# A recommender tower on one core: products of the last half as soon as its rows are there, two other halves through the layers beside its way through memory, tables subtracted within their pair

## The chip, the core and the metric

The kernel runs on one core of a Trainium2 chip. Its engines are named as the profile names them: PE (TensorE; its weight loads are PEld), DVE (VectorE), ACT (ScalarE), POOL (GpSimd) and SP (SyncE, which only starts transfers). The metric is the device time of one execution in microseconds.

## What is computed

For 2048 samples, 26 embedding rows of 128 numbers are looked up in 26 tables (one of 125000 rows, nine of 12500, four of 1250, twelve of 1000). With the sample's dense row that makes 27 vectors. All products of two different vectors (26 with the dense row, 325 among the tables' rows) and twice the dense row go through three layers:

```
sd = einsum('bfd,bd->bf', e, dense)
ss = einsum('bfd,bgd->bfg', e, e);  pairs = ss[:, iu, ju]
h = concatenate([dense, sd, pairs, dense], axis=1)
h = maximum(h @ W_top1 + b_top1, 0)      # 607 -> 512
h = maximum(h @ W_top2 + b_top2, 0)      # 512 -> 256
y = h @ W_top3                           # 256 -> 1
```

## The kernel before

The 2048 samples go in 8 chunks m of 256, each in two halves q of 128. Everything is fp32; a matmul of fp32 is two passes in the profile. Each engine runs its own program in the order in which the code is written, and waits on semaphores; no scheduler stands behind it.

*Vectors.* For 17 tables POOL gathers a half's rows, one table a gather (L275), in five groups t of four, four, four, four and one table; the dense row is in the fifth group. PE transposes a group into one of two PSUM banks psT (`transposes`, L672), and ACT copies it into `vec` (`copy_transposes`, L452). The other nine tables, of 1000 rows each, lie in SBUF as an upper part `table_hi` and a remainder `table_lo`. DVE compares ids with row numbers into one-hot columns (`onehots`, L598), four operations a group c for a pair of tables, four groups a pair, in a ring of four groups; PE multiplies them with both parts of the table (`look_up`, L649), and ACT copies the result into `vec`.

*Setup.* For each of the nine tables ACT rounds the loaded table to `table_hi`, then copies that into PSUM (in banks that later hold products), and DVE subtracts it from the loaded table (`upper`, `split` L576). The nine tables are taken in five pairs; PE looks up chunk 0 pair by pair, and its look-up of a pair waits for both remainders.

*Products.* For each group of four samples PE makes four small matmuls of a sample's 27 vectors with 26 of them, each into a strip of 32 partitions of psG (`products_of`, L700); a half is four pieces of 32 matmuls. ACT copies two pieces at a time into `gram`. Transfers store `gram` to memory in four strips (`store_blocks`, L226) and load it back in another layout, 351 rows of products in three tiles t of 117, two transfers a tile (`load_blocks`, L241).

*Layers.* `mlp(m, u, h, q)`: h = 0 and 1 are the two halves of layer 1 (L726 dense, L730 products), h = 2 is layer 2 (L737), h = 3 layer 3 (L742); ACT makes the activations and starts the output.

*Order.* In step m PE looks up and transposes chunk m+1, makes chunk m's products and runs chunk m-1's layers between them. Chunks 0 to 5 go through memory whole; chunks 6 and 7 by halves. The program of `last_step` is: PE makes the products of (7, 0) with the layers of (6, 0) between the pieces; then it takes the five groups of (7, 1), transposed one by one, with the four parts of the layers of (6, 1) between them; then the products of (7, 1); then all layers of (7, 0) and of (7, 1). ACT and DVE share the copies of (7, 1)'s transposes. SP starts stores and loads of (6, 1), then of (7, 0), then its share of (7, 1): two strips, two of six loads. ACT starts the other two strips and four loads.

Of the kernel before, what the change touches and what calls it, by code (L numbers as in the profile page):

```python
# [6 lines left out]
SMALL = 9  # L7
# [27 lines left out]
def dlrm_tower(nc: bass.Bass, dense, ids, small_ids, tables, w_pairs, w_top1, b_top1, w_top2, b_top2, w_top3, out):  # L35
# [8 lines left out]
    ALU = mybir.AluOpType  # L44
# [9 lines left out]
    P = 128  # L54
# [62 lines left out]
    with ctx:  # L117
# [6 lines left out]
        def sem(name):  # L124
# [35 lines left out]

        psT = [pb(f"psT{i}", [P, 512]) for i in range(BANKS)]
# [3 lines left out]
        psG = [two_psG[:, i, :] for i in range(2)]  # L165
        psM = [two_psM[:, i, :, :] for i in range(2)]
# [12 lines left out]
        upper_ready = sem("upper_ready")  # L179
# [21 lines left out]
        last_copied = sem("last_copied")  # L201
        half_stored = [sem(f"half_stored{i}") for i in range(2 * Q)]
        half_loaded = [sem(f"half_loaded{i}") for i in range(2 * Q)]
        half_y_stored = [sem(f"half_y_stored{i}") for i in range(2 * Q)]

# [40 lines left out]
        SP_BLOCKS = [(0, 0), (1, 0)]  # L246
        ACT_BLOCKS = [b for b in ALL_BLOCKS if b not in SP_BLOCKS]
# [46 lines left out]
        def _(sp):  # L294
# [155 lines left out]
        def _(act):  # L450
# [22 lines left out]
            def mlp(m, h, q=None):  # L473
# [6 lines left out]
                if h < 2:  # L480
                    if h == 1 and q is not None and m > WHOLE:

                        act.wait_ge(half_y_stored[half(m - 1, q)], 16)
                    elif h == 1 and not (isinstance(m, int) and m == 0):
# [36 lines left out]
            def last_step(m, u):  # L521
# [5 lines left out]
                for t in range(NT):  # L527
                    if t % 2 == 0:
                        copy_transposes(m, u, 1, t)
                    if t < MLP_FILLS:  # L530
                        mlp(m - 1, t, 1)
                for g in range(BATCHES):
                    batch(m, u, 1, g)

                act.wait_ge(gram_copied, BATCHES * Q * (m + 1))
                store_blocks(act, m, u, 1, range(S // 2, S), half_stored[half(m, 1)])
                for q in range(Q):
                    for h in range(MLP_FILLS):
                        if q == 0 and h == 2:
# [285 lines left out]
```

## Time and profile before

| | us |
|---|---|
| median of 3 runs (386.88 to 390.6) | 386.92 |
| the profiled execution's own time | 389.39 |
| its span, first to last instruction | 387.6 |
| PE busy (matmuls) | 339.3 |
| POOL busy | 259.6 |
| DVE busy | 194.2 |
| ACT busy | 193.7 |

The span is divided by the chain of waits: from the last instruction back to what released each one. A row of the chain is a start, a duration and an engine with its line; "issue" is time in which the engine waited for nothing that the profile shows. Rows of the timeline give the engine, line, operation, tiles written and read, and in brackets the idle time before and what ended it. SPq and ACTq rows are the issuing of transfers, not the transfers.

### The profile page before, as it was taken

What the parts mean: (1) busy time and instruction counts of PE and PEld (TensorE: products, weight loads), DVE (VectorE), ACT (ScalarE), POOL (GpSimd) and SP (SyncE); (2) the same over time, 40 slices, a digit from 0 to 9 for tenths busy, and PEclk for the clock granted to TensorE, in tenths of its full rate; (3) what the DMA queues carried; (4) which work ended last, traced back from release to release, by engine and by line L of the source; (5) the groups of instructions that cost most, each with busy time, mean ns of one, the idle gap of its engine ahead of it and who ended that gap; (6) DMA issues with size and microseconds to landing.
All of it is one profiled execution on the core that took longest, in us unless ns stands there. A gap on an engine that the chain in (4) does not pass through costs nothing.

```text
span 387.6 us, 14163 instructions
## 1 busy us (share of the span) xinstructions
PE 339.3 (88%) x6056; PEld 306.1 (79%) x6056; DVE 194.2 (50%) x589; ACT 193.7 (50%) x235; POOL 259.6 (67%) x280
## 2 busy tenths in 40 slices
PE   0456689799899998999899999999999999898767
PEld 0456678799788887989788998889888999787656
DVE  1678689559811785248713873196416852002000
ACT  1687425476614664366615664456355554534211
POOL 6777777777777777777777777777777777730000
PEclk9988699899989999999999999999999999999888
DMA  5999857445672258525542456245533552242120
GB/s 136 241 229 244 175 127 170 98 101 140 127 130 69 75 134 137 112 69 143 137 119 71 114 146 138 71 102 145 137 76 80 130 125 64 65 87 50 29 39 2
DMA packets 58562, 44.43 MB, mean 115 GB/s; under 512 B 37123, under 2 KB 52419, under 8 KB 58504
## 3 DMA queue, kind: packets, MB, share of 16 engines
q1 hardware_dynamic: 48172, 25.46, 31.3%
q0 software_dynamic: 8704, 17.84, 17.4%
q8 instruction: 48, 0.79, 0.8%
q10 hardware_dynamic: 1628, 0.26, 0.4%
q14 instruction: 10, 0.08, 0.1%
HBM read 37.78 MB, written 5.76 MB: 112 GB/s over the span
## 4 chain that ended last, share of the span: by engine, by line
PE 61%; DMA 17%; SPq 9%; issue 5%; ACT 4%; DVE 2%; ACTq 1%; POOL 1%
PE psL L649 26%; PE psM L730 10%; PE psG L700 8%; DMA pairs<-products 7%; DMA products<-gram 7%; PE psM L737 6%; PE psT L672 5%; SPq L226 4%; SPq L241 4%; PE psM L726 4%; DMA rows<-in_tbl,index 2%; ACT vec L452 2%; PE psM L742 1%; ACT gram L452 1%; DVE onehot L598 1%
## 5 line engine op out<-in xcount | busy, mean ns | idle before, releaser
L275 POOL DMA_INDIRECT rows<-in_tbl,index x272 | 258.5, 950 | 83.6 <-issue 79.5
L598 DVE TENSOR_SCALAR onehot<-wanted,row_of 125x256 fp32r<-125x256 int32 x576 | 180.8, 384 | 136.8 <-PE psL L649 128.0
L649 PE MATMUL psL<-onehot,table_hi 125*128 125x256 f32 x576 | 154.2, 303 | 12.7 <-issue 7.1
L649 PE MATMUL psL<-onehot,table_lo 125*128 125x256 f32 x576 | 146.5, 290 | 0.0
L649 PEld LDWEIGHTS psL<-onehot,table_hi 125*128 125x128 f32 x576 | 114.6, 199 | 15.6 <-issue 7.4
L649 PEld LDWEIGHTS psL<-onehot,table_lo 125*128 125x128 f32 x576 | 114.6, 199 | 0.4 <-issue 0.4
L452 ACT ACTIVATE vec<-psT 128x512 f32<-128x512 f32 (+1 forms) x78 | 87.7, 1124 | 41.2 <-PE psT L672 41.1
L452 ACT ACTIVATE vec<-psL 128x512 f32<-128x512 f32 (+1 forms) x40 | 44.4, 1109 | 46.9 <-PE psL L649 45.2
L700 PEld LDWEIGHTS psG<-vec 128*27 128x27 f32 x4096 | 46.0, 104 | 23.3 <-issue 18.2
L700 PE MATMUL psG<-vec 128*27 128x26 f32 x4096 | 55.1, 192 | 7.4 <-issue 5.6
L672 PE MATMUL psT<-ident,rows 128*128 128x128 f32 x288 | 45.2, 274 | 15.0 <-DMA rows<-in_tbl,index 15.0
L672 PEld LDWEIGHTS psT<-ident,rows 128*128 128x128 f32 x288 | 33.8, 141 | 15.4 <-issue 15.4
L730 PE MATMUL psM<-pairs,w1p 117*128 117x256 f32 (+3 forms) x192 | 43.0, 360 | 0.0
L730 PEld LDWEIGHTS psM<-pairs,w1p 117*128 117x128 f32 (+1 forms) x192 | 34.1, 194 | 4.3
L452 ACT ACTIVATE gram<-psG 123x416 f32<-123x416 f32 x32 | 30.6, 956 | 12.3 <-PE psG L700 11.6
L487 ACT ACTIVATE hid<-psM 128x512 f32<-128x512 f32 (+1 forms) x20 | 10.2, 512 | 50.4 <-PE psM L730 50.4
L737 PE MATMUL psM<-hid,w 128*128 128x256 f32 (+1 forms) x160 | 30.1, 339 | 0.1
L726 PE MATMUL psM<-dense_t,w1d 128*128 128x256 f32 (+1 forms) x80 | 23.4, 378 | 7.3 <-DMA pairs<-products 6.5
L737 PEld LDWEIGHTS psM<-hid,w 128*128 128x128 f32 x160 | 25.4, 191 | 2.6 <-ACT hid L487 0.4
L726 PEld LDWEIGHTS psM<-dense_t,w1d 128*128 128x128 f32 x80 | 14.7, 213 | 10.2 <-DMA pairs<-products 5.9
L489 ACT ACTIVATE hid<-psM,b 128x256 f32<-128x256 f32 (+1 forms) x10 | 4.3, 432 | 18.4 <-PE psM L737 14.7
L452 ACT ACTIVATE table_hi<-vec 125x1024 fp32r<-125x1024 f32 x6 | 6.4, 1064 | 12.5 <-DMA vec<-in_tbl 12.5
(28 smaller groups left out, 74.9 us busy)
## 6 DMA issues: line engine op xcount, KB each, us to landing
wanted<-in_small_ids SPq DMA_DIRECT2D x32, 256.0 KB, 6.6
rows<-in_tbl,index POOLq DMA_INDIRECT x272, 2.5
products<-gram SPq DMA_DIRECT2D x24, 175.5 KB
vec<-in_tbl SPq DMA_DIRECT2D x6, 448.0 KB
pairs<-products SPq DMA_DIRECT2D x18, 104.0 KB
products<-gram SPq DMA_DIRECT2D x14, 87.8 KB
rows<-in_r_dense_features SPq DMA_DIRECT2D x16, 64.0 KB
wanted<-in_small_ids SPq DMA_DIRECT2D x8, 128.0 KB
```

Of the source, the lines that this page charges most:

```text
L226: eng.dma_start(mine[:, :, s, :], gram[u][STRIP * s:STRIP * s + V, :, groups]).then_inc(done, 16)
L241: eng.dma_start(to[r:r + sequences * n, t, samples], part).then_inc(done, 16)
L275: pool.indirect_dma_start(out=rows[q][:, v * D:(v + 1) * D], out_offset=None, in_=tables[GATHERED[v]], in_offset=bass.IndirectOffsetOnAxis ...
L452: return act.activation(o, i, ACT.Copy)
L487: act.activation(hid1[:, 2 * h:2 * h + 2, samples], psM[h][:, :, samples], ACT.Relu).then_inc(mlp_copied, 1)
L598: last = dve.tensor_scalar(onehot[:, c % RING, k, f, :], wanted[0:KP, slot, f, :], row_of[0:KP, o:o + 1], None, ALU.is_equal)
L649: last = pe.matmul(psL[bank][:, f * CHUNK:(f + 1) * CHUNK], part[:, 2 * pair + f, o * D:(o + 1) * D], onehot[:, c % RING, k, f, :], start= ...
L672: last = pe.transpose(psT[bank][:, v % 4 * P:(v % 4 + 1) * P], rows[q][:, v * D:(v + 1) * D], ident[:, :])
L700: last = pe.matmul(psG[g][STRIP * s:STRIP * s + V, n * W:(n + 1) * W], vec[u][:, at:at + V], vec[u][:, at:at + W], start=True, stop=True)
L726: pe.matmul(to, w1d[:, j * P:(j + 1) * P], dense_t[u][:, :, groups], start=True, stop=False)
L730: last = pe.matmul(to, w1p[0:end, t, j * P:(j + 1) * P], mine[0:end, t, samples], start=False, stop=t == KT - 1)
L737: last = pe.matmul(psM[0][:, j, samples], w2[:, t, j * P:(j + 1) * P], hid1[:, t, samples], start=t == 0, stop=t == J1 - 1)
```

## The change

In the setup ACT no longer copies `table_hi` to PSUM; DVE subtracts `table_hi` in SBUF from the loaded table. DVE makes two of a pair's four one-hot groups, then the pair's two subtractions, then the other two groups. DVE clears the two banks of products once, at its start.

In the last step PE transposes group h of (7, 1) behind part h of (6, 0)'s layers, then the fifth group; DVE makes all copies of them, the dense part too. Then come half of layer 1 of (6, 1), the products of (7, 1) in one block (pieces in four banks, copied piece by piece by DVE), the rest of layer 1 of (6, 1), and layer 1 of (7, 0). Layers 2 and 3 take (7, 0) and (6, 1) together, 256 columns. Of (7, 1)'s layer 1 the dense part is put in front of that, and its tiles follow behind it, each with its own semaphore. Activations of this part are shared by ACT and DVE. The stores and loads of (7, 0) and of (7, 1) are both split over SP and ACT, two strips and three loads each.

```diff
-        two_psG = pb("psG", [P, 2, 512])
-        two_psM = pb("psM", [P, 2, 2, CHUNK])
...
-        upper_parts = [two_psG[:, :, :].rearrange("p i n -> p (i n)"),
-                       two_psM[:, :, :, :].rearrange("p i k n -> p (i k n)")]
+        psG = [pb(f"psG{i}", [P, 512]) for i in range(2)]
+        psM = [pb(f"psM{i}", [P, 2, CHUNK]) for i in range(2)]
...
+        SP_LAST = [(0, 0), (1, 0), (2, 1)]
+        ACT_LAST = [(0, 1), (1, 1), (2, 0)]
...
+        def store_last(eng, m, u, strips):
+            eng.wait_ge(last_gram, PIECES)
+            store_blocks(eng, m, u, 1, strips, half_stored[half(m, 1)])
+        def load_last(eng, m, which):
+            eng.wait_ge(half_stored[half(m, 1)], 16 * STORES)
...
+            for block in which:
+                load_blocks(eng, m, 1, [block], tile_loaded[block[0]])
...
             def last_step(m, u):
                 store_half(m - 1, 1 - u, 1, range(S))
                 load_half(m - 1, 1, ALL_BLOCKS)
-                store_half(m, u, 0, range(S))
-                load_half(m, 0, ALL_BLOCKS)
-                store_half(m, u, 1, range(S // 2))
-                load_half(m, 1, SP_BLOCKS)
+                store_half(m, u, 0, range(S // 2))
+                load_half(m, 0, SP_LAST)
+                store_last(sp, m, u, range(S // 2))
+                load_last(sp, m, SP_LAST)
...
-                for t in range(NT):
-                    if t % 2 == 0:
-                        copy_transposes(m, u, 1, t)
-                    if t < MLP_FILLS:
-                        mlp(m - 1, t, 1)
-                for g in range(BATCHES):
-                    batch(m, u, 1, g)
-                act.wait_ge(gram_copied, BATCHES * Q * (m + 1))
-                store_blocks(act, m, u, 1, range(S // 2, S), half_stored[half(m, 1)])
-                for q in range(Q):
-                    for h in range(MLP_FILLS):
-                        if q == 0 and h == 2:
-                            act.wait_ge(half_stored[half(m, 1)], 16 * STORES)
...
-                            load_blocks(act, m, 1, ACT_BLOCKS, half_loaded[half(m, 1)])
-                        mlp(m, h, q)
+                act.wait_ge(gram_copied, BATCHES * (Q * m + 1))
+                store_blocks(act, m, u, 0, range(S // 2, S), half_stored[half(m, 0)])
+                act.wait_ge(half_stored[half(m, 0)], 16 * STORES)
...
+                load_blocks(act, m, 0, ACT_LAST, half_loaded[half(m, 0)])
+                store_last(act, m, u, range(S // 2, S))
+                act.wait_ge(last_full, 3)
+                act.activation(hid1[:, 0:2, :], psM[0][:, :, :], ACT.Relu).then_inc(last_act, 1)
+                load_last(act, m, ACT_LAST)
...
             def upper(i):
                 act.wait_ge(staged_ready[i % STAGES], 32 * (i // STAGES + 1))
                 copy(table_hi[:, i, :], staged[i % STAGES][0:KP, :]).then_inc(hi_ready, 1)
-                act.wait_ge(hi_ready, i + 1)
...
-                copy(upper_parts[i % 2][0:KP, :], table_hi[:, i, :].bitcast(fp32)).then_inc(upper_ready, 1)
...
-                dve.wait_ge(upper_ready, i + 1)
-                dve.tensor_tensor(table_lo[:, i, :], staged[i % STAGES][0:KP, :], upper_parts[i % 2][0:KP, :],
+                dve.wait_ge(hi_ready, i + 1)
+                dve.tensor_tensor(table_lo[:, i, :], staged[i % STAGES][0:KP, :], table_hi[:, i, :].bitcast(fp32),
                                   ALU.subtract).then_inc(lo_ready, 1)
...
+            for i in range(2):
+                clear = dve.memset(psG[i][:, :], 0.0)
+            clear.then_inc(products_clear, 1)
             dve.wait_ge(constants_ready, 2)
             for pair in range(NPAIRS):
-                onehots(0, pair, range(0, RING))
+                onehots(0, pair, range(0, CS // 2))
                 for i in range(2 * pair, min(2 * pair + 2, SMALL)):
                     split(i)
-                onehots(0, pair, range(RING, CS))
+                onehots(0, pair, range(CS // 2, CS))
...
-                for t in range(1, NT, 2):
-                    vs = TGROUPS[t]
+                for t, vs in enumerate(TGROUPS):
...
                     dve.wait_ge(t_full, t_fill(m, 1, t) + 1)
-                    dve.tensor_copy(places(u, 1, vs[0], len(vs)),
-                                    psT[t_fill(m, 1, t) % BANKS][:, 0:len(vs) * P].rearrange("d (v b) -> d v b", b=P))\
+                    dve.tensor_copy(places(u, 1, vs[0], len(vs)), bank[:, 0:len(vs) * P].rearrange("d (v b) -> d v b", b=P))\
                         .then_inc(last_copied, 1)
...
+                for piece in range(PIECES):
...
+                    dve.wait_ge(last_products, piece + 1)
+                    dve.tensor_copy(gram[u][0:USED, :, at:at + LAST_PIECE].rearrange("a b n -> a n b"),
+                                    last_bank(piece)[0:USED, 0:LAST_PIECE * W].rearrange("a (n b) -> a n b", n=LAST_PIECE))\
+                        .then_inc(last_gram, 1)
+                dve.wait_ge(last_full, 4)
...
+                dve.tensor_scalar(hid1[:, 2:4, :], psM[1][:, :, :], 0.0, None, ALU.max).then_inc(last_dve, 1)
...
+                    dve.wait_ge(last_full, 5 + j)
+                    dve.tensor_scalar(last_hid2[:, j, :], psG[j][:, 0:CHUNK], b2[:, j:j + 1], 0.0, ALU.add, ALU.max)\
+                        .then_inc(last_dve, 1)
...
+            def last_products_of(m, u, piece):
+                if piece == 0:
+                    pe.wait_ge(last_copied, LAST_COPIES)
+                if piece < 2:
+                    pe.wait_ge(gram_copied, BATCHES * Q * m + piece + 1)
+                for n in range(LAST_PIECE):
+                    last = four_products(last_bank(piece), u, 1, piece * LAST_PIECE + n, n)
+                last.then_inc(last_products, 1)
             def last_step(m, u):
                 for h in range(MLP_FILLS):
                     products_of(m, u, 0, h)
                     mlp(m - 1, 1 - u, h, 0)
-                for t in range(NT):
-                    transposes(m, u, 1, t)
-                    if t < MLP_FILLS:
-                        mlp(m - 1, 1 - u, t, 1)
+                    transposes(m, u, 1, h)
+                transposes(m, u, 1, NT - 1)
...
+                layer1(m - 1, 1 - u, 0, 1).then_inc(last_full, 1)
                 for piece in range(PIECES):
-                    products_of(m, u, 1, piece)
-                for n, v, q in ((m, u, 0), (m, u, 1)):
-                    for h in range(MLP_FILLS):
-                        mlp(n, v, h, q)
+                    last_products_of(m, u, piece)
...
+                layer1(m - 1, 1 - u, 1, 1).then_inc(last_full, 1)
+                for h in range(2):
+                    layer1(m, u, h, 0).then_inc(last_full, 1)
+                first = [psT[j // 2][:, j % 2 * P:(j % 2 + 1) * P] for j in range(J1)]
+                for j in range(J1):
+                    pe.matmul(first[j], w1d[:, j * P:(j + 1) * P], dense_t[u][:, :, SUBGROUPS:],
+                              start=j % 2 == 0, stop=False, skip_group_check=True)
...
+                pe.wait_ge(last_gram, PIECES)
+                pe.wait_ge(last_act, 1)
+                layer2(0, both, psG[0][:, both], range(0, 2))
+                pe.wait_ge(last_dve, 1)
+                layer2(0, both, psG[0][:, both], range(2, J1)).then_inc(last_full, 1)
+                layer2(1, both, psG[1][:, both], range(J1)).then_inc(last_full, 1)
+                pe.wait_ge(last_dve, 3)
+                layer3(both, last_hid2, psL[0][0:1, both]).then_inc(last_full, 1)
...
+                for t in range(KT):
+                    pe.wait_ge(tile_loaded[t], 32)
...
+                    for j in range(J1):
+                        last = pe.matmul(first[j], w1p[0:end, t, j * P:(j + 1) * P], last_pairs[0:end, t, second],
+                                         start=False, stop=t == KT - 1, skip_group_check=True)
...
+                pe.wait_ge(last_act, 2)
...
+                    layer2(j, second, psM[j][:, 0, second], range(0, 2))
+                pe.wait_ge(last_dve, 5)
...
+                    layer2(j, second, psM[j][:, 0, second], range(2, J1)).then_inc(last_full, 1)
+                pe.wait_ge(last_act, 3)
+                pe.wait_ge(last_dve, 6)
+                layer3(second, last_hid2, psL[1][0:1, 0:P]).then_inc(last_full, 1)

```

DVE's instructions at its start, in the setup, before (names: tile written, then tiles read; psG and psM are PSUM):

```order
L598 TENSOR_SCALAR onehot<-wanted,row_of 125x256 x16
L576 TENSOR_TENSOR table_lo<-vec,psG 125x1024
L576 TENSOR_TENSOR table_lo<-vec,psM 125x1024
L598 TENSOR_SCALAR onehot<-wanted,row_of 125x256 x16
L576 TENSOR_TENSOR table_lo<-vec,psG 125x1024
```

And of the change, at the same place:

```order
L631 MEMSET psG 128x512 x2
L626 TENSOR_SCALAR onehot<-wanted,row_of 125x256 x8
L604 TENSOR_TENSOR table_lo<-vec,table_hi 125x1024 x2
L626 TENSOR_SCALAR onehot<-wanted,row_of 125x256 x16
L604 TENSOR_TENSOR table_lo<-vec,table_hi 125x1024 x2
```

The 16 one-hots between two subtractions are now the second half of one pair and the first half of the next. PE's instructions in the last step, before, from the last piece of (7, 0)'s products:

```order
L700 MATMUL psG<-vec 27x26 x32
L742 MATMUL psM<-hid,w 1x128 x2
L672 MATMUL psT<-ident,rows 128x128 x4
L726 MATMUL psM<-dense_t,w1d 128x128
L730 MATMUL psM<-pairs,w1p 128x128 x3
L726 MATMUL psM<-dense_t,w1d 128x128
L730 MATMUL psM<-pairs,w1p 128x128 x3
L672 MATMUL psT<-ident,rows 128x128 x4
```

And of the change, from the same piece to the products of (7, 1) (psG and psL hold them):

```order
L740 MATMUL psG<-vec 27x26 x32
L800 MATMUL psM<-hid,w 1x128 x2
L732 MATMUL psT<-ident,rows 128x128 x6
L782 MATMUL psM<-dense_t,w1d 128x128
L786 MATMUL psM<-pairs,w1p 128x128 x3
L782 MATMUL psM<-dense_t,w1d 128x128
L786 MATMUL psM<-pairs,w1p 128x128 x3
L740 MATMUL psG<-vec 27x26 x64
L740 MATMUL psL<-vec 27x26 x64
```

The transposes of (7, 1) no longer alternate with the layers of (6, 1), and only half of that layer 1 is ahead of the products. ACT's transfers in the last step, in the change, in front of its last activations:

```order
L233 DMA products<-gram 702x1x32 [waits gram_copied]
L233 DMA products<-gram 702x1x32
L248 DMA rows<-products 13x128 [waits last_ones_ready,half_stored2]
L248 DMA rows<-products 13x128
L248 DMA rows<-products 104x1x128
L233 DMA products<-gram 702x1x32 [waits last_gram]
L233 DMA products<-gram 702x1x32
L566 ACTIVATE hid<-psM 128x512 [waits last_full]
L248 DMA rows<-products 13x128 [waits last_ones_ready,half_stored3]
```

The first two and the three loads behind them, of (7, 0), were SP's alone; the last half's store stands behind them on both queues.

## Rows read from the trace of the kernel before

**Rows 1.** Chain of waits, 300 to 388 us: start us, duration us, what

```profile
347.25 2.34 DMA pairs<-products
...
350.12 0.67 PE psM L730 x6
350.79 0.22 PE psM L726 x2
...
361.13 2.29 issue
...
365.91 5.14 DMA products<-gram
...
372.64 3.10 DMA rows<-products
```

**Rows 2.** Timeline, ACT's queue at the end: start, duration, what, idle time before

```profile
364.91 2.37 ACTq L226 DMA_DIRECT2D products<-gram  x2
...
386.00 0.24 ACTq L497 DMA_DIRECT2D out<-hid  x1
```

**Rows 3.** The page's groups: busy us, mean ns, idle before, its releaser

```profile
L275 POOL DMA_INDIRECT rows<-in_tbl,index x272 | 258.5, 950 | 83.6 <-issue 79.5
```

**Rows 4.** Timeline of POOL: last gather of (7, 0)'s first group; last gather of all

```profile
305.04 1.07 POOL L275 DMA_INDIRECT rows<-in_tbl,index  x1 [0.30 <-issue]
...
342.83 0.94 POOL L275 DMA_INDIRECT rows<-in_tbl,index  x1 [0.30 <-issue]
```

**Rows 5.** DMA issues, 320 to 388 us: what, count, median us from issue to landing

```profile
rows<-in_tbl,index POOLq DMA_INDIRECT x19, 2.5
```

**Rows 6.** Timeline of PE and DVE in chunk 7: transposes, a piece of products, a copy

```profile
314.05 0.60 PE L672 MATMUL psT<-ident,rows 128*128 128x128 f32 x4
...
338.42 0.73 PE L700 MATMUL psG<-vec 128*27 128x26 f32 x64 [1.21 <-ACT vec L452]
...
352.16 1.17 DVE L623 COPY vec<-psT 128x512 f32<-128x512 f32 x1 [14.55 <-PE psT L672]
```

**Rows 7.** Chain of waits, setup

```profile
23.38 2.27 DVE table_lo L576 x2
...
25.69 5.57 PE psL L649 x32
...
35.20 5.56 PE psL L649 x32
...
44.47 6.51 PE psL L649 x32
...
54.96 2.35 PE psL L649 x16
```

**Rows 8.** Timeline, setup: DVE and ACT

```profile
19.52 3.86 DVE L598 TENSOR_SCALAR onehot<-wanted,row_of 125x256 fp32r<-125x256 int32 x12 [0.41 <-PE psL L649]
...
19.79 1.06 ACT L452 ACTIVATE table_hi<-vec 125x1024 fp32r<-125x1024 f32 x1 [0.52 <-DMA vec<-in_tbl]
...
41.74 1.07 ACT L452 ACTIVATE table_hi<-hid 125x1024 fp32r<-125x1024 f32 x1
...
52.67 0.69 DVE L610 TENSOR_TENSOR w1d<-vec 128x512 f32<-128x512 f32 x1
```

**Rows 9.** Stretches: length, busy PE, PEld, DVE, ACT, POOL, PEclk, DMA share, GB/s

```profile
374.30:381.10 6.80, 6.00 (x29) 5.45 (x28) 0.00 (x0) 0.77 (x2) 0.00 (x0) 0.50 0.03 9
```

**Rows 10.** DMA queues, 359 to 364 us: packets, MB, share of 16 engines

```profile
q8 instruction: 1, 0.02, 1.6%
```

**Rows 11.** Chain of waits, 300 to 388 us: layers 2 and 3 and an activation

```profile
328.34 3.46 PE psM L737 x16
...
354.35 1.80 PE psM L737 x16
...
384.27 0.37 ACT hid L489
...
384.95 0.61 PE psM L742 x4
```

More of the change, by code:

```diff
@@ L480, in mlp @@
                 if h < 2:
[L481 to L484 removed]
+                    if h == 1 and not (isinstance(m, int) and m == 0):
                         act.wait_ge(y_stored, 16 * m)
@@ L673, in transposes, with four_products @@
                 last.then_inc(t_full, 1)
+            def four_products(bank, u, q, i, n):
+                for s in range(S):
+                    at = (q * P + i * S + s) * V
+                    last = pe.matmul(bank[STRIP * s:STRIP * s + V, n * W:(n + 1) * W],
+                                     vec[u][:, at:at + V], vec[u][:, at:at + W], start=True, stop=True)
+                return last
             def products_of(m, u, q, piece):
@@ L719, in mlp @@
                         pe.wait_ge(half_loaded[half(m, q)], 16 * LOADS)
-                if h < 2 and mlp_fill(m, q) > 0:
-                    pe.wait_ge(mlp_copied, mlp_fill(m, q) - 1 + h)
-                if h < 2:
-                    for j in range(2 * h, 2 * h + 2):
-                        to = psM[h][:, j % 2, samples]
-                        pe.matmul(to, w1d[:, j * P:(j + 1) * P], dense_t[u][:, :, groups], start=True, stop=False)
-                        for t in range(KT):
-                            end = KR + 1 if t == 0 else KR
-                            last = pe.matmul(to, w1p[0:end, t, j * P:(j + 1) * P], mine[0:end, t, samples],
-                                             start=False, stop=t == KT - 1)
@@ L732, in mlp @@
-                if h == 2:
-                    for j in range(J2):
-                        for t in range(J1):
-                            if j == 0 and t % 2 == 0:
-                                pe.wait_ge(mlp_copied, mlp_fill(m, q) + t // 2 + 1)
-                            last = pe.matmul(psM[0][:, j, samples], w2[:, t, j * P:(j + 1) * P], hid1[:, t, samples],
-                                             start=t == 0, stop=t == J1 - 1)
+                for j in range(2 * h, 2 * h + 2):
+                    to = psM[h][:, j % 2, samples]
+                    pe.matmul(to, w1d[:, j * P:(j + 1) * P], dense_t[u][:, :, groups], start=True, stop=False)
+                    for t in range(KT):
+                        end = KR + 1 if t == 0 else KR
+                        last = pe.matmul(to, w1p[0:end, t, j * P:(j + 1) * P], mine[0:end, t, samples],
+                                         start=False, stop=t == KT - 1)
@@ new lines, in layer1, with layer2, layer3 @@
+                return last
+            def layer2(j, samples, to, ts):
+                for t in ts:
+                    last = pe.matmul(to, w2[:, t, j * P:(j + 1) * P], hid1[:, t, samples],
+                                     start=t == 0, stop=t == J1 - 1)
+                return last
+            def layer3(samples, of, to):
+                for t in range(J2):
+                    last = pe.matmul(to, w3[:, t:t + 1], of[:, t, samples], start=t == 0, stop=t == J2 - 1)
+                return last
@@ new lines, in last_step @@
+                layer2(1, both, psG[1][:, both], range(J1)).then_inc(last_full, 1)
+                pe.wait_ge(last_dve, 3)
+                layer3(both, last_hid2, psL[0][0:1, both]).then_inc(last_full, 1)
+                second = slice(P, CHUNK)
+                for t in range(KT):
+                    pe.wait_ge(tile_loaded[t], 32)
+                    end = KR + 1 if t == 0 else KR
+                    for j in range(J1):
+                        last = pe.matmul(first[j], w1p[0:end, t, j * P:(j + 1) * P], last_pairs[0:end, t, second],
+                                         start=False, stop=t == KT - 1, skip_group_check=True)
+                        if t == KT - 1 and j % 2 == 1:
+                            last.then_inc(last_full, 1)
```

99 lines of the change are left out of this document (71 added, 28 removed).

## The prediction

> **What bounds the kernel now.** Read the chain of waits first, from its end. It shows three regimes. In the setup, up to 54.96 us, TensorE (PE) and VectorE (DVE) take turns: the chain goes from DVE's two subtractions to 32 look-up matmuls of PE and back, at 25.69, 35.20 and 44.47 us [rows 7]. From there to about 337 us it is PE work almost without a break. Then comes a serial end: a half's products go to memory and back, a small network runs, and the next half's products wait behind it in PE's order. The last half's store leaves at 364.9, its loads land at 375.74 (the row's 372.64 plus 3.10), and PE then needs until 387.6 [rows 1, 2].
>
> The second thing to see is an engine that the chain hardly names. GpSimd (POOL) starts 272 gathers; each is 0.95 us, and 79.5 of its 83.6 us of idle time are the fixed gap between two of them [rows 3]. So it runs at 1.25 us a gather from the first microseconds to the last one at 342.83 [rows 4], whatever PE does. A gather lands 2.5 us after its issue [rows 5]. Nothing that starts earlier in PE can pull the rows of the last half in front of 342.83 + 2.5 = 345.3. This is a floor for the first half of the change.
>
> **Setup: subtracting between the half groups.** Before, DVE makes all 16 one-hot operations of a pair of tables, then both subtractions, and only then may PE start; the ring of one-hots is as long as a pair, so DVE cannot run ahead while PE reads. After, 8 one-hots stand before the subtractions and 8 behind them. Prices: 12 one-hots took 3.86 us, so 0.32 each [rows 8]; two subtractions 2.27 us [rows 7]. Pair 1: DVE's first 8 one-hots end at about 20.8 (19.52 plus four of the 12), the table that the second subtraction needs is in its upper form at 20.85 [rows 8], so PE may start at 20.85 + 2.27 = 23.1 instead of 25.69. From here DVE has 16 x 0.32 + 2.27 = 7.4 us a pair without a wait for PE's end: PE starts pair 2 at 30.5, pair 3 at 37.9, pair 4 (one table) at about 43. Before, the starts were 9.3 to 9.5 us apart [rows 7].
>
> The subtraction's second operand moves from PSUM to SBUF. No row shows that form at 1024 elements; the nearest is the sum of two SBUF tiles, 0.69 us for 512 [rows 8], thus at most 1.4 for 1024; below, nothing suggests under 1.0. I keep 1.13. ScalarE (ACT) loses nine copies of about 1 us, hidden then and now. The two added clears of PSUM lie in DVE's first idle microseconds, before ids have landed.
>
> How early the main part starts depends on PE's clock. 32 look-ups took 5.57 us, and 6.51 us in the slowest pair [rows 7]; under 7.4, so DVE stays the pace. Pair 4 ends at 45 if PE is fast, and at 48.2 if the last 48 matmuls take the slowest pair's 0.2 us each. ACT took up the last table at 41.74 without a recorded wait [rows 8], which makes 45.7 the latest by that path. So the main part starts 6.8 to 10 us before 54.96.
>
> **What of it arrives.** The rows of chunk 7's first half, first group, were asked for at 305.04 and landed at 307.5 [rows 4, 5]; PE transposed them at 314.05 [rows 6]. That is the least slack of PE behind POOL; it is 6.5 us. An earlier PE stops there. I carry **6.5 us** of the 6.8 to 10 into the last chunk; if that one gather lands late, 4.
>
> **The end.** Call (6,1) the second half of chunk 6, and so on. The first products of (7,0) move from 338.42 [rows 6] to 331.9.
> - The groups of (7,1) are now transposed between the networks of (6,0). The last group's gather lands at 345.3, so its two transposes end at 345.7. DVE, which takes all these copies now, needs 1.17 us for 512 elements [rows 6]: 0.67 for this group and 0.34 for its dense part, done at 346.9.
> - PE first runs half of layer 1 for (6,1). Its loads landed at 349.59 [rows 1], now 343.1: no wait. Cost 2 x (0.22 + 0.67) = 1.8 us [rows 1]: 347.5.
> - The products of (7,1): four pieces of 0.63 (the next instruction after 0.73, less overlap [rows 6]), 2.5 us. Before, the same 128 products stopped for 2.29 us with nothing to wait for [rows 1], while a transfer of the instruction queue ran [rows 10]. They still stand in one block, so I keep it: 352.3.
> - DVE's copy of the last piece, 208 elements at 1.17/512 each, 0.5: **352.9** against 364.9 before.
> - Memory: store 364.91 to 371.05, loads to 375.74 [rows 1], 6.1 and 4.7 us. The last half is spread over SP and ACT as before; loads now three and three instead of two and four, which I cost at nothing gained. Loads land at **363.7**. Queued ahead on both queues are the stores and loads of (7,0); their products end at about 341 (331.9, plus four pieces, three layers of 1.8, three transposes), ACT's copy and the output of (6,0) take it to 344.3, then 6.1 + 4.7: landed at 355.1, issued by about 352.5. So they just don't hold the last store; a microsecond later they would.
> - Beside it PE runs the other half of layer 1 for (6,1) to 354.1, waits for (7,0) until 355.1, then 3.6 us of layer 1, 0.9 for the four dense parts, 3.46 for layer 2 on 256 columns [rows 11], 0.35 for DVE's bias step, 0.9 for layer 3 (an estimate from 0.61 for 128 [rows 11]): **364.3**. Path and memory end almost together.
> - Then only (7,1) is left: 12 products with loaded pairs, 24 passes of 0.11, 2.6; the first activation starts 0.4 before their end; activations 0.4 each, layer 2 1.8, layer 3 0.61 [rows 11]; a copy 0.4; output as before, 386.00 to 387.6 [rows 2], 1.6. Sum 7.4, against 11.9 before, where PE was at its lower clock: **371.7**.
>
> The profiled execution spans 387.6 and its own time is 389.39; the median of the runs is 386.92. I take the difference of spans, 15.9 us, from the median: **371.0 us**.
>
> **A rule against a row.** The row first: 2.29 us of PE idle inside the block of products, ended by nothing but an instruction transfer [rows 1, 10]. The Trainium skill, page "Runtime: NRT & Kernel Launch", section "Instruction fetch mechanics", says that fetching runs ahead by itself and that crossing a block boundary is mostly hidden. By the row the sum is 371.0; by that rule the gap would not come back and the sum would be 368.7. The row decides; the other case is a rival below.
>
> **Rivals.**
> 1. *The setup's gain doesn't reach the end* (gathers land late at 305, or PE's slow clock stretches pairs 3 and 4). With no gain at all, the loads of (6,1) are back at 349.6, (7,0) is back 6.5 us later, and each later step with it: 378 of span, 377.3. For it: pieces of the setup at the lower clock. Against: DVE's 7.4 us a pair hides a slow PE. 0.14.
> 2. *The last network runs at PE's lower clock.* Between 374.30 and 381.10 the granted clock was 0.50, the 1.2 GHz level, after PE had been idle waiting for loads [rows 9]. If PE idles before the last tiles again, 2.6 + 1.8 + 0.6 double: +5, 376. Against: the other two halves now fill that wait. The Trainium skill, "TensorE: Matmul & The Clock Gate", section "What's actually happening", says that the slower clock is the default and activity lifts it; the trace agrees (0.50 behind idle time). 0.14.
> 3. *No instruction gap.* The next instructions are there in time, and the block of products runs through: 371.0 less 2.29, 368.7. For it: where blocks start against the kernel's instructions has moved, and single pieces in the main part ran without a gap (0.73 [rows 6]). Against: the block is as long as before. 0.13.
> 4. *Slower than before.* PE's lower clock from 345.7 on. All its work from there, 20 us at full rate (1.8 + 2.5 + 1.8 + 3.6 + 0.9 + 3.5 + 0.9 + 2.6 + 1.8 + 0.6), lies in series now, so it would be 40, and 391 results. It decides only if the clock stays down for over 16 of these 20 us. Before, the longest such stretch at the end was 6.8 us [rows 9]. 0.04.
>
> **How the numbers follow.** The forecast has 0.55; its own range is 369 to 374 (slack 4 instead of 6.5 adds 1.5 to 2.5 us, a faster last load takes 2 away). The range over all cases, 366 to 378, takes in rivals 1 to 3, both ends of the setup and of the slack. Faster by over 1%: the forecast and rivals 1 to 3, 0.96 less a little for causes not seen, 0.95. Rival 4 and the unseen share the rest: 0.02 within 1% (what a measurement of this kernel can just tell from no change), 0.03 slower.
>
> **What would show it.** Right: pair starts about 7.4 us apart and look-ups of chunk 1 before 48.3; PE waiting for gathers near 307; last gather still at 343; the products of (7,1) ending near 352 with an idle gap of 2 us in them; the last loads landing near 364 with PE busy until then; under 8 us behind them. Wrong: POOL's gathers issued earlier or later than now; the last store waiting for (7,0)'s loads; PE idle before the last tiles, or a clock of 0.50 behind them.

## The result, and the profile after

| | before | after |
|---|---|---|
| median of 20 runs, us | 388.4 (383.67 to 394.18) | 382.71 (378.09 to 387.41) |
| the profiled execution's own time, us | 389.39 | 385.89 |
| its span, us | 387.6 | 382.9 |
| its last gather, issued at | 342.83 | 345.65 |

The ratio to before is 0.9856, 95% interval 0.9825 to 0.9887: about 1.4% faster. 371.0 was forecast and the range ended at 378. The profiled execution of after is 3.2 us above its median, that of before 1.0 above, so a difference of a few microseconds between two traces says nothing by itself.

The setup came as forecast. Chain of waits of after, the ends of the pairs' subtractions (answers to [rows 7]):

```profile
22.07 1.21 DVE table_lo L604
...
29.32 1.21 DVE table_lo L604
...
36.58 1.21 DVE table_lo L604
...
41.48 1.19 DVE table_lo L604
...
45.89 2.37 PE psL L712 x16
...
54.45 2.64 issue
```

PE may start the pairs at 23.28, 30.53, 37.79 and 42.67, and the main part (the look-ups of chunk 1 and all behind them) begins at 45.89, 9.1 us before 54.96. But GpSimd paid for it. Timelines of POOL, then of DVE, in the same stretch:

```profile
20.89 0.94 POOL L304 DMA_INDIRECT rows<-in_tbl,index  x1 [0.30 <-issue]
22.14 1.96 POOL L304 DMA_INDIRECT rows<-in_tbl,index  x1 [0.30 <-issue]
24.40 0.94 POOL L304 DMA_INDIRECT rows<-in_tbl,index  x1 [0.31 <-issue]
...
29.39 1.96 POOL L304 DMA_INDIRECT rows<-in_tbl,index  x1 [0.30 <-issue]
...
36.65 1.96 POOL L304 DMA_INDIRECT rows<-in_tbl,index  x1 [0.30 <-issue]
```

```profile
20.88 2.40 DVE L604 TENSOR_TENSOR table_lo<-vec,table_hi 125x1024 fp32r<-125x1024 f32 x2
...
28.13 2.40 DVE L604 TENSOR_TENSOR table_lo<-vec,table_hi 125x1024 fp32r<-125x1024 f32 x2
...
35.39 2.40 DVE L604 TENSOR_TENSOR table_lo<-gram,table_hi 125x1024 fp32r<-125x1024 f32 x2
```

The gather that begins 0.07 us into a pair's second subtraction takes 1.96 us instead of 0.95, and ends 0.82 us behind the subtraction's end (24.10 and 23.28). The gather that begins together with the first one (20.89 and 20.88) takes 0.94. By these rows it counts which of the two has begun when the other one comes. These three gathers are the chief part of the 2.8 us by which the last gather now comes later. The trace of before already had such a gather, beside the sum of two SBUF tiles at 52.67 from which the forecast took its price [rows 8]; it, too, ends 0.81 us behind that sum:

```profile
52.75 1.42 POOL L275 DMA_INDIRECT rows<-in_tbl,index  x1 [0.30 <-issue]
```

Then the lead melts. First transposes of the fifth group of (m, 0) on PE's timelines, us (names of experiments follow below; "both" is no_pairs_gather_less; tail_only has the setup of before):

| m | before | after | tail_only | psum_split | gather_less | no_pairs | both |
|---|---|---|---|---|---|---|---|
| 0 | 50.8 | 41.7 | 48.6 | 43.8 | 43.4 | 42.9 | 44.9 |
| 1 | 87.4 | 80.3 | 81.3 | 81.3 | 83.7 | 81.0 | 80.2 |
| 2 | 131.2 | 125.6 | 125.2 | 123.5 | 125.8 | 122.3 | 119.8 |
| 4 | 215.1 | 213.2 | 207.9 | 209.2 | 210.1 | 205.5 | 199.4 |
| 6 | 296.5 | 298.4 | 292.6 | 295.9 | 295.3 | 290.9 | 281.6 |
| 7 | 336.8 | 338.4 | 332.3 | 335.7 | 335.0 | 331.9 | 321.7 |
| last gather | 342.8 | 345.7 | 343.3 | 342.9 | 327.7 | 342.8 | 325.2 |

Of 9.1 us after has 5.6 left at chunk 2 and none at chunk 6. Each column is one execution: tail_only, with the setup and the main part of before, is 4.5 us ahead of before at chunk 7. So gaps of that size between columns can't be given to an edit; that the lead is worth nothing is carried by the medians below. PE's waits in its main part, 46 to 338 us (us in total, times, longest):

```profile
PE psM L782 <- DMA pairs<-products: 6.1, 4, 2.3
PE psT L732 <- DMA rows<-in_tbl,index: 3.2, 2, 2.9
PE psL L712 <- issue: 2.6, 1, 2.6
PE psG L740 <- issue: 2.5, 5, 0.9
```

Before, from 55 to 337 us, it was 5.5 us for pairs, 2.3 of issue and nothing for gathers. The longest new wait, in the chain of after:

```profile
88.85 6.13 DMA rows<-in_tbl,index
...
95.03 1.11 PE psT L732 x4
```

A gather issued at 88.85 landed 6.13 us later; the forecast had 2.5 [rows 5]. Three stretches behind such stops (the columns are those of [rows 9]), and a fourth near the end:

```profile
94.50:101.30 6.80, 6.27 (x88) 5.89 (x89) 1.87 (x6) 2.09 (x3) 5.12 (x6) 0.50 0.86 163
190.10:193.50 3.40, 3.40 (x10) 2.69 (x9) 0.00 (x0) 0.00 (x0) 2.49 (x4) 0.50 0.90 157
275.40:278.80 3.40, 3.40 (x10) 2.72 (x9) 0.00 (x0) 0.00 (x0) 2.59 (x3) 0.50 0.92 143
360.75:367.55 6.80, 5.90 (x29) 5.60 (x28) 0.00 (x0) 0.60 (x1) 0.00 (x0) 0.50 0.43 69
```

The granted clock was 0.50, the 1.2 GHz level, behind the 2.9 us wait for rows, behind two waits for pairs (1.4 us to 189.08, 2.2 us to 274.52), and behind the stop that ends at 359.11 (among the products of (7,1), shown below). After the first two or three chunks the lead is lost in such pieces.

The end. Chain of waits of after, from the first products of (7,0):

```profile
339.99 0.74 PE psG L740 x51
...
351.70 0.95 ACTq L233
...
352.69 5.38 DMA products<-gram
...
359.55 3.07 DMA rows<-products
...
362.66 0.80 PE psM L782 x2
363.46 1.28 PE psM L786 x6
...
369.73 3.47 PE psG L793 x16
...
374.79 2.88 PE psT L888 x24
...
377.69 2.07 PE psM L793 x16
```

The chain runs through the way of (7,0) through memory; the last half's tiles start right behind layer 3 of the others, with their loads already there. From the fifth group's transposes of (7,0) to the end it is 44.5 us, against 50.8 before: 6.3 us gained there, more than the 4.7 us between the two spans.

### The profile page after: what moved, and what is told of

It reads as the page before. It is cut to its first block, busy times and chain, and to the rows that moved or that the text cites. A ratio compares the mean times of both kernels' runs of the same rounds, so it can differ in the third digit from the quotient of the medians.

```text
span 382.9 us, 14105 instructions
## 1 busy us (share of the span) xinstructions
PE 335.6 (88%) x6036; PEld 301.1 (79%) x6036; DVE 205.1 (54%) x606; ACT 175.5 (46%) x208; POOL 262.3 (68%) x280
## 4 chain that ended last, share of the span: by engine, by line
PE 58%; DMA 16%; SPq 10%; DVE 6%; issue 5%; ACT 3%; POOL 1%; ACTq 1%
PE psL L712 20%; PE psM L786 11%; PE psG L740 8%; PE psM L793 6%; DMA pairs<-products 6%; PE psT L732 5%; DMA products<-gram 4%; DVE onehot L626 4%; SPq L233 4%; PE psM L782 4%; DMA rows<-in_tbl,index 4%; SPq L248 4%; DVE table_lo L604 2%; ACT gram L487 1%; POOL rows L304 1%
## 5 line engine op out<-in xcount | busy, mean ns | idle before, releaser
L304 POOL DMA_INDIRECT rows<-in_tbl,index x272 | 261.2, 960 | 83.8 <-issue 79.9
L626 DVE TENSOR_SCALAR onehot<-wanted,row_of 125x256 fp32r<-125x256 int32 x576 | 182.1, 386 | 133.4 <-PE psL L712 125.8
L712 PE MATMUL psL<-onehot,table_hi 125*128 125x256 f32 x576 | 149.7, 298 | 11.5 <-issue 6.1
L712 PE MATMUL psL<-onehot,table_lo 125*128 125x256 f32 x576 | 141.8, 284 | 0.0
L712 PEld LDWEIGHTS psL<-onehot,table_hi 125*128 125x128 f32 x576 | 111.0, 193 | 12.4 <-issue 4.4
L712 PEld LDWEIGHTS psL<-onehot,table_lo 125*128 125x128 f32 x576 | 111.2, 193 | 2.7 <-issue 2.7
L487 ACT ACTIVATE vec<-psT 128x512 f32<-128x512 f32 (+1 forms) x75 | 84.4, 1126 | 48.5 <-PE psT L732 48.5
L487 ACT ACTIVATE vec<-psL 128x512 f32<-128x512 f32 (+1 forms) x40 | 44.5, 1112 | 39.1 <-PE psL L712 38.1
L519 ACT ACTIVATE hid<-psM 128x512 f32<-128x512 f32 (+1 forms) x14 | 7.9, 567 | 39.1 <-PE psM L786 39.1
L793 PE MATMUL psM<-hid,w 128*128 128x256 f32 (+1 forms) x128 | 25.8, 355 | 0.0
L793 PEld LDWEIGHTS psM<-hid,w 128*128 128x128 f32 x128 | 21.5, 190 | 2.4 <-ACT hid L570 0.2
L654 DVE COPY vec<-psT 128x512 f32<-128x512 f32 (+1 forms) x5 | 5.2, 1082 | 8.5 <-PE psT L732 8.5
```

The source lines that it names most:

```text
L304: pool.indirect_dma_start(out=rows[q][:, v * D:(v + 1) * D], out_offset=None, in_=tables[GATHERED[v]], in_offset=bass.IndirectOffsetOnAxis ...
L487: return act.activation(o, i, ACT.Copy)
L519: act.activation(hid1[:, 2 * h:2 * h + 2, samples], psM[h][:, :, samples], ACT.Relu).then_inc(mlp_copied, 1)
L626: last = dve.tensor_scalar(onehot[:, c % RING, k, f, :], wanted[0:KP, slot, f, :], row_of[0:KP, o:o + 1], None, ALU.is_equal)
L712: last = pe.matmul(psL[bank][:, f * CHUNK:(f + 1) * CHUNK], part[:, 2 * pair + f, o * D:(o + 1) * D], onehot[:, c % RING, k, f, :], start= ...
L793: last = pe.matmul(to, w2[:, t, j * P:(j + 1) * P], hid1[:, t, samples], start=t == 0, stop=t == J1 - 1)
```

## The experiments

Ratios are to before, on the same chip; in square brackets the 95% interval. Before had medians of 387.4 to 388.8 in these comparisons. The experiments ran on four chips, so versions are compared with each other by their ratios first.

**The two halves of the change alone.** setup_only is before with the diff's setup and the old last step. tail_only is the changed kernel with the whole setup of before:

```diff
-                onehots(0, pair, range(0, CS // 2))
+                onehots(0, pair, range(0, RING))
...
-                onehots(0, pair, range(CS // 2, CS))
+                onehots(0, pair, range(RING, CS))
```

and with the subtraction from PSUM, as in psum_split below; the words "still subtracting from SBUF" in its expectation don't fit the kernel that ran.

> The kernel before with the new setup alone (old last step). Theory A (GpSimd's pace is the floor of the main part, and the subtraction from SBUF pushes its gathers back by 3 us): look-ups of chunk 1 start 9 us earlier, the last gather is issued 3 us later (near 345.7), first transposes of chunk 7 within 2 us of before; time within 2 us of before, about 388 to 390. Theory B (the lead is lost by TensorE's own waits for memory and its lower clock, GpSimd does not matter): also about 388, but with no gather ending a wait of TensorE. The prediction's step (6.5 us arrive): about 382.

> The changed kernel with one-hots and subtractions in the old order (all sixteen one-hots, then both subtractions; still subtracting from SBUF). Theory A: the lead is worth nothing at the end, so the time is that of the changed kernel within 1.5 us, 381 to 384. If the lead did arrive, this kernel would lose it: 389.

setup_only: 389.25 us, ratio 1.0054 [1.0019, 1.0089], a little slower; last gather at 345.74, waits for gathers at 101.48 (1.95 us) and 312.59 (0.91). tail_only: 380.04 us, 0.9800 [0.9746, 0.9853], a microsecond under the 381 to 384 of its expectation. The new last step makes the gain; the setup's 9 us are worth nothing at the end, or less.

**The subtraction's operand.** psum_split keeps the new order and takes the operand from PSUM:

```diff
-                dve.wait_ge(hi_ready, i + 1)
-                dve.tensor_tensor(table_lo[:, i, :], staged[i % STAGES][0:KP, :], table_hi[:, i, :].bitcast(fp32),
+                dve.wait_ge(upper_ready, i + 1)
+                dve.tensor_tensor(table_lo[:, i, :], staged[i % STAGES][0:KP, :], upper_parts[i % 2][0:KP, :],
```

> The changed kernel with the subtraction's second operand back in PSUM (ScalarE copies it there as before), the new order of one-hots and subtractions kept. Theory A: no gather of the setup takes longer than 1.5 us, the last gather is issued near 342.9 instead of 345.7, and the time falls by 2 to 3 us, to 380. Theory B: the last gather comes earlier, the time stays within 1 us of the changed kernel, 382.7.

379.61 us, 0.9772 [0.9718, 0.9825]; the changed kernel has 0.9856 [0.9825, 0.9887]. POOL's group in psum_split, then in after:

```profile
L309 POOL DMA_INDIRECT rows<-in_tbl,index x272 | 258.5, 950 | 83.7 <-issue 82.0 <-DMA index<-in_ids 1.1 <-PE psT L739 0.6
```

```profile
L304 POOL DMA_INDIRECT rows<-in_tbl,index x272 | 261.2, 960 | 83.8 <-issue 79.9 <-PE psT L732 2.7 <-DMA index<-in_ids 1.1
```

No gather takes over 1.10 us, those beside a subtraction 0.94 to 0.95 from 18 us on, and the last is issued at 342.87 again, as theory A expected. The edit also brings ScalarE's copies back and drops the two clears, but the gathers that were long stood beside the subtractions. So the SBUF operand made the gathers late. It costs about 3 us at the end (382.71 to 379.61); the two intervals just touch. Against tail_only (0.9800) psum_split has the setup's lead and not its late gathers, and gains nothing clear of the intervals. The Trainium skill, page "SBUF — State Buffer", section "Who interferes with whom", says that a VectorE instruction with two inputs in SBUF contends with a GpSimd instruction that reads SBUF. The traces agree: 1.96 against 0.95 us for a gather, whose list of rows lies in SBUF, where the subtraction had begun first.

**Two floors.** gather_less leaves out the seventeenth table's gathers from chunk 1 on. no_pairs, on psum_split, leaves the products out of layer 1 of chunks 0 to 5 (it multiplies weights in their place), so PE doesn't wait for them there. no_pairs_gather_less does both. In the last two SyncE also starts each load later, behind layer 3 of the chunk before instead of layer 1, that of (6,0) too.

```diff
-                        if v < G:
+                        if v < G and (t < NT - 1 or (isinstance(m, int) and m == 0)):
```

```diff
-                mine = last_pairs if m == NCHUNK - 1 else pairs
+                mine = w1p if q is None else last_pairs if m == NCHUNK - 1 else pairs
...
-                    if q is None:
-                        pe.wait_ge(pairs_ready, 16 * LOADS * (m + 1))
...
-                    sp.wait_ge(mlp_full, mlp_fill(WHOLE - 1, None) + 2)
+                    sp.wait_ge(mlp_full, mlp_fill(WHOLE - 1, None) + 4)
```

> The changed kernel without the gathers of the seventeenth table from chunk 1 on (its rows stay those of chunk 0, so that table's part is left out): 32 gathers a chunk instead of 34. Theory A: GpSimd's floor falls by 2.5 us a chunk, the lead arrives and the time falls to 374 to 377. Theory B: within 1.5 us of the changed kernel, 382.7.

> The kernel psum_split, but layer 1 of chunks 0 to 5 multiplies part of its own weights instead of the products loaded from memory (their share of the result is wrong), and TensorE asks for the loads only at layer 3, 13 us later; all stores and loads still run. In psum_split TensorE waited 8.6 us for these loads. Theory C (the way through memory, not GpSimd, takes the lead away): no such wait, first transposes of chunk 7 about 3 us earlier, where the gathers stop it; 376 to 377.5. Theory A (GpSimd alone): the lead ends at the gathers as in psum_split, 379.6 within 1. Theory D (instruction fetch and the lower clock behind each stop take it): 379.6 within 1.

> The kernel no_pairs, and without the gathers of the seventeenth table from chunk 1 on. Neither GpSimd nor the way through memory can hold TensorE in the main part. If these two are what takes the lead, chunks follow each other every 40.0 us, and the time is 370 to 373. Theory D: instruction stops near 58 and 65 us and the lower clock behind them remain, about 6 us of the lead stay lost, 376 to 377.

gather_less: 378.18 us, 0.9724 [0.9673, 0.9776]: 4.5 us under the changed kernel, but only 0.5% under psum_split, where GpSimd merely has its old pace, and the intervals overlap; it met neither theory's time. no_pairs: 382.64, 0.9865 [0.9821, 0.9909], above psum_split, though the intervals just overlap, and outside what theories A, C and D expected. no_pairs_gather_less: 371.68, 0.9560 [0.9489, 0.9631], as expected for both floors. PE's largest waits in the main part of gather_less, of no_pairs, and of both:

```profile
PE psM L782 <- DMA pairs<-products: 6.9, 5, 2.1
PE psL L712 <- issue: 4.0, 1, 4.0
```

```profile
PE psT L739 <- DMA rows<-in_tbl,index: 6.0, 6, 1.9
PE psL L719 <- issue: 2.7, 1, 2.7
```

```profile
PE psG L747 <- issue: 3.8, 5, 1.7
PE psL L719 <- issue: 1.6, 1, 1.6
```

With the gathers out of the way PE waits for pairs; with the pairs out of the way it waits for gathers; with both gone, chunks 1 to 7 follow each other every 40.3 us ((321.7 - 80.2) / 6; after: 43.0), and the clock never falls between 55 and 320 us. Theory A alone fell with gather_less. Theory D fell with both: stops for instructions are still there (5.4 us, none over 1.7), and chunk 7 comes 15.1 us ahead of before. How much of that is the setup's lead, and how much the waits that before had too, stays open, since both cuts were not tried on the old setup.

The time of no_pairs doesn't settle theory C. Its PE comes to chunk 7 3.8 us ahead of psum_split's, as theory C had it, and is then held by the edit itself. SyncE's timeline, the load of (6,0), in psum_split and in no_pairs, and PE's in no_pairs:

```profile
324.35 3.75 SPq L253 DMA_DIRECT2D pairs<-products  x6
```

```profile
330.40 3.76 SPq L253 DMA_DIRECT2D pairs<-products  x6
...
337.25 0.77 PE L787 MATMUL psM<-dense_t,w1d 128*128 128x128 f32 x2 [2.31 <-DMA pairs<-products]
```

The load that PE waits for starts 6 us later than in psum_split, though PE is earlier, because it now stands behind layer 3 of chunk 5. The clock is at 0.50 from 335.2 to 342.0 and from 359.1 to 365.9. The same edit holds no_pairs_gather_less for 1.98 us at 326.79, so without that its time would be rather under 371.68. Theory C alone is tested by shift, further below, which leaves nothing out.

**The last step.** early (on psum_split) draws the four pieces of (7,0) together, ahead of layers 2 and 3 of (6,0); early_spread also puts other matmuls between the pieces of (7,1):

```diff
-                for piece in range(PIECES):
-                    last_products_of(m, u, piece)
+                last_products_of(m, u, 0)
...
+                layer1(m - 1, 1 - u, 1, 1, [2])
+                last_products_of(m, u, 1)
+                layer1(m - 1, 1 - u, 1, 1, [3]).then_inc(last_full, 1)
+                last_products_of(m, u, 2)
...
+                last_products_of(m, u, 3)
```

> The kernel psum_split with the four pieces of products of (7,0) drawn together: in front of the second and third layers of (6,0) instead of one behind each; ScalarE stores them before its activations of these layers. If the way of (7,0) through memory sets the end: products stored 3 us earlier, loads landed near 358 instead of 360.4; but the rest of layer 1 of (6,1) ended at 360.1 in psum_split, behind the instruction stop of 2.4 us and the lower clock, so only 0 to 1 us is gained: 378.6 to 379.6. If the way through memory alone counted: 377.2.

> The kernel early, and the pieces of products of (7,1) have other matmuls between them (the rest of layer 1 of (6,1), the dense parts), so that their instructions can arrive. If instruction fetch makes the stop in the block: no stop over 0.6 us in it, no lower clock behind it, layer 1 of (7,0) starts 3 to 4 us earlier than in psum_split (360.4), time 376 to 377. If the stop has another cause it stays, and the time is that of early, 379.

> The kernel early_spread once more, on the chip of the two others: 376 to 378, no stop over 0.6 us among the products of the last half, and no gather of 8.5 us as in its first trace.

early: 379.15, 0.9803 [0.9745, 0.9860], as psum_split and as expected: the way of (7,0) alone doesn't set the end. early_spread: 376.92, 0.9733 [0.9683, 0.9782], and again 378.07, 0.9753 [0.9702, 0.9804]. (In the first trace one gather took 8.5 us; the second is shown.) Timeline of PE, the last piece:

```profile
356.42 0.50 PE L748 MATMUL psL<-vec 128*27 128x26 f32 x36
357.09 0.41 PE L748 MATMUL psL<-vec 128*27 128x26 f32 x28 [0.17 <-issue]
```

In place of 2.40 us in after:

```profile
359.11 0.24 PE L740 MATMUL psL<-vec 128*27 128x26 f32 x4 [2.40 <-issue]
```

During the stop in after, from 356.7 to 359.1, one transfer of the instruction queue ran (0.9 us). The stop goes when the block is broken up, and no fall of the clock follows until the program's end. That late instructions make it fits both, and isn't shown apart from them. The gain over psum_split, 0.2 to 0.4%, and that over early on the same chip, 0.7%, are inside the intervals.

**A version that gives the way through memory more time.** shift (on psum_split) runs each part of the layers one slot later; shift_early_spread adds the last step of early_spread with layer 1 of (6,0) later; shift_ordered moves ScalarE's activation ahead of a store and two groups of transposes ahead of layers.

```diff
-                        if h < PIECES:
-                            if q == 1 and not first:
-                                mlp(m - 1, 1 - u, h)
+                        if q == 1 and not first and h > 0:
+                            mlp(m - 1, 1 - u, h - 1)
+                        if h < PIECES:
                             products_of(m, u, q, h)
```

> The kernel psum_split, but in the main part each of the four parts of the layers of the chunk before runs one slot later (with the second to fifth group of transposes instead of the first to fourth), 4 us more for the products' way through memory. Nothing is left out. Theory E (two floors a microsecond or two apart, GpSimd's gathers and the way through memory; taking one away only moves TensorE's waits to the other, and the last step's own wait for (6,0) takes the rest): no wait for pairs in the main part, waits for gathers in its place, first transposes of chunk 7 near those of no_pairs, and the time within 2 us of psum_split, 378 to 382. Theory C (memory alone): 376.

> The kernel shift with the last step of early_spread, where layer 1 of (6,0) also comes behind two pieces of products and the first transposes, so that its loads have time. Theory E: TensorE is held only by the gathers, the last of which lands near 345.4; from there copies, spread products and the way through memory give loads landed near 365 and an end near 373: 372 to 375 of time. If the lead is lost elsewhere: 377, as early_spread.

> The kernel shift_early_spread with two things of its last step in another order: ScalarE makes the activation behind the second half of layer 1 of (6,0) ahead of its store of (7,0), and TensorE takes the third and fourth groups of transposes ahead of layers 2 and 3 of (6,0). In shift_early_spread TensorE waited 1.91 us for that activation and ran at the lower clock for 3.4 us behind it, and the last transposes came at 350.6, 5 us after the last gather landed. If this order kept the lead from the end: last transposes at 346 to 347.5, last loads landed near 366, time 374 to 376. If the lead is lost elsewhere: 378 to 379, as before.

shift: 380.76, 0.9806 [0.9755, 0.9857], no better than psum_split. That is against theory C (376) and inside theory E's range; only the last step's wait for (6,0), which theory E names too, was made by the edit of no_pairs. The waits for pairs are gone, and in the main part stands

```profile
PE psT L739 <- DMA rows<-in_tbl,index: 8.0, 4, 4.4
```

shift_early_spread: 378.70, 0.9756 [0.9710, 0.9803], a miss; its own order held PE for an activation (1.91 us at 345.83) and the last transposes came at 350.6. shift_ordered: 378.75, 0.9722 [0.9654, 0.9790], a miss too: its trace shows two waits for gathers, 5.2 us at 107.74 and 3.4 at 276.69, the clock at 0.50 for 6.8 us near each, and last transposes at 352.1. The best versions lie at 0.972 to 0.976, 1.0 to 1.3% under the changed kernel, and can't be told from one another. The lead doesn't reach the end in any of them; what would bring it there without leaving work out stays open.

## Why the prediction missed

**The setup** was right: pair starts within 0.4 us of the forecast, the main part at 45.89 in the forecast 45 to 48.2. The subtraction from SBUF takes 1.21 us instead of the 1.13 kept. Its price for GpSimd was not seen, though the gather beside the row that gave the price was already long.

**What of it arrives** is the step that failed: "I carry 6.5 us of the 6.8 to 10 into the last chunk". Measured were -1.6 us at the transposes of (7,0), and setup_only, with the setup alone, was 0.5% slower than before. Two numbers of the step were wrong, and one assumption. The gather's 2.5 us to landing came from the last 68 us, where few transfers run; the last gathers of a chunk's first group landed 5.1 to 6.9 us after issue in chunks 1 to 6 of after (by the last rise of their semaphores). Before, the same groups had taken 2.4 to 4.5 us, so the trace of before would have given only part of it: with an earlier PE other transfers ran beside them, which is argued, not tried. GpSimd's own schedule, taken as fixed whatever the setup does, moved by 2.8 us. With these the tightest place is no longer at (7,0) but in (6,0). Before, the last gather of its first group was issued at 262.46 and its transposes came at 273.04, and 10.6 less 2.8 less the 5.8 that its landing took in after leaves 2.0 us; the second group, by the same estimate (267.57, 280.47, landing 8.8 us), leaves 1.3. And one floor was assumed where there are two: the way through memory, which before already held PE for 1.7 us each at 107.00, 150.98 and 193.10, takes the lead where the gathers don't. That is shown by the waits of gather_less, of no_pairs and of shift, and by the time of both cuts together.

**The end**, by the forecast's own steps from a span of 371.7 to 382.9: products of (7,0) start at 339.99 instead of 331.9, +8.1; from there to its layer 1 22.7 us instead of 23.2, -0.5; from layer 1 to the end of layer 3 12.1 instead of 9.2, +2.9, of which the 6.8 us at 0.50 explain most (three matmuls, six passes, 1.28 instead of 0.67); the rest 8.1 instead of 7.4, +0.7. Together 11.2. So the structure of the new end was read rightly; its start was not, and the lower clock, put at nothing there, cost most of 2.9 us.

**The rivals.** Rival 1, that the setup's gain doesn't reach the end, is the one that came and had 0.14; its 377.3 was too low, since it allowed for no lead lost below zero and no slower clock. Rival 2 came in part: the clock did fall, behind the instruction stop, not at the last tiles. Rival 3 fell: the stop in the block stayed (2.40 us), and early_spread shows what removes it. The rule of the Trainium skill, page "Runtime: NRT & Kernel Launch", section "Instruction fetch mechanics", that block crossings are mostly hidden, agrees with the spread pieces (0.17 us) and not with this block. Rival 4 fell. The 371.68 of no_pairs_gather_less meets the forecast's 371 by coincidence: it leaves work out, its PE came to chunk 7 8.6 us ahead of the forecast, and its end took 46.8 us from there instead of 41.4.

## What to carry to other kernels

A gain early in a stream that another engine paces arrives only as far as the slack of the tightest group, counted with that group's own landing time, which the change itself can lengthen, and not with one from a quiet stretch. When one floor is found, look for the next within a microsecond or two of it: here neither gather_less nor shift came clear of psum_split, and both cuts together went 8 us below it. An edit that is free on its own engine is to be looked at on the engine that sets the pace: the SBUF operand cost 0.08 us on VectorE and about 3 us at the end. And an experiment that takes a wait away has to leave the transfers behind it where they were: no_pairs moved a load by 6 us and so made a wait of its own.

## What the runs showed of the hardware

- A GpSimd gather that began inside a VectorE subtraction with both inputs in SBUF ended 0.82 us behind it and so took up to 1.96 us. One that began within 0.01 us of the subtraction's start took 0.94; those beside subtractions with an input in PSUM took 0.94 to 0.95 (psum_split, from 18 us on). It doesn't strike every pair: in gather_less two of three had a long gather.
- A gather took 6.13 us from issue to landing in a stretch with the DMA engines busy for 0.55 of the time, and the last one 2.8 us, at 0.29 (rows below). That the other loads are the cause is argued from this, not tried.

```profile
88.80:95.00 6.20, 3.33 (x86) 2.92 (x84) 4.43 (x15) 2.46 (x3) 4.83 (x5) 0.96 0.55 118
...
344.40:348.50 4.10, 4.10 (x95) 3.90 (x94) 1.18 (x1) 0.98 (x2) 1.89 (x2) 1.00 0.29 73
```

- Stops of PE of 1.4 to 2.9 us in after came with 3.4 or 6.8 us at the lower clock, though not each time (none behind 2.34 us at 147.19). So a wait can cost more than its length.
